# One program for the mean and the gated layer of a four-layer graph network, with the gated layer's normalisation in chunks

### What does this kernel compute?

```python
h = maximum(layernorm(x), 0); x = x + elu(attention(h, adj))        # layer 0, 8 heads
h = maximum(layernorm(x), 0)                                        # layer 1, "mean"
agg = mask @ h / maximum(deg, 1)
x = x + relu(concat([h @ W_self + b_self, agg @ W_nb + b_nb]) @ W_comb + b_comb)
state = maximum(layernorm(x), 0)                                    # layer 2, "gated"
for _ in range(5):
    a_in, a_out = A @ (state @ in_W.T + in_b), A.T @ (state @ out_W.T + out_b)
    a = concat([a_in, a_out, state])
    r, z = sigmoid(a @ r_W.T + r_b), sigmoid(a @ z_W.T + z_b)
    h_hat = tanh(concat([a_in, a_out, r * state]) @ h_W.T + h_b)
    state = (1 - z) * state + z * h_hat
x = x + tanh(state @ o1_W.T + o1_b) @ o2_W.T + o2_b
h = maximum(layernorm(x), 0); x = x + hard_attention(h, adj)        # layer 3
```

### What was edited?

The mean and the gated layer share one block; each engine runs its part of the mean layer and then that of the gated layer. The gated layer's normalisation (`NodeStream`) runs in four groups of four tiles, woven into the mean layer's queues, and its transposes are placed between the mean layer's sums and outputs. The gated layer's first sums are cut into quarters of four node tiles. All four chunks of degrees are summed in the attention layer, after the last head's products, through two PSUM banks. The mean layer's fp16 parts lie in another part of SBUF, and the gated weights are read back once the mean layer's sums are done. The computation is otherwise the same.

```diff
@@ attention_layer
+    degrees = DegreeRows(c, "a", tuple(range(NC)), 0)
 (TensorE, after the heads)
+            pe.wait_ge(evacuated, PSUM_BANKS + BANKS * (H - 1))
+            degrees.tensor(pe)
 (ScalarE, in the loop over four groups g, after the group's Exp)
+                degrees.keep(act, g)
@@ DegreeRows.tensor
         for n, j in enumerate(self.chunks):
+            bank = self.bank + n % self.banks
+            if n >= self.banks:
+                pe.wait_ge(self.kept, n - self.banks + 1)
...
+    def keep(self, act, n):
+        act.wait_ge(self.made, n + 1)
+        j = self.chunks[n]
+        self.nc.scalar.activation(self.rows[0:34, j * CH:(j + 1) * CH], self.c.psum[0:34, self.bank + n % self.banks, :],
+                                  ACT.Copy).then_inc(self.kept, 1)
@@ class NodeStream(NodeValues), new, GROUP = 4
+    def stats(self, dve, g, x_made):
+        for t in tiles:
+            dve.wait_ge(x_made, t + 1)
+            nc.vector.bn_stats(self.stats_of[:, t, :], self.x[:, t, :]).then_inc(self.stats_ready, 1)
...
+    def turns(self, pe, g):
+        for t in range(self.GROUP * g, self.GROUP * (g + 1)):
+            pe.wait_ge(self.low, t + 1)
+            pe.wait_ge(self.high, t + 1)
+            if t >= 2:
+                pe.wait_ge(self.kept_dve if t % 2 else self.kept_act, t // 2)
+            for k in range(4):
+                last = self.nc.tensor.transpose(self.c.bank16(6 + t % 2)[:, k * P:(k + 1) * P],
+                                                self.sp[:, t, k * P:(k + 1) * P], self.c.ident[:, :])
+            last.then_inc(self.turned, 1)
@@ mean_layer, TensorE
-            degrees.tensor(pe)
             nodes.tensor(pe)
...
-            pe.wait_ge(degrees.kept, 2)
             sums_of(1)
...
-            for j in range(NC):
-                if j and j + 1 < NC:
-                    sums_of(j + 1)
-                outputs(j)
+        outputs(0)
+        sums_of(2)
+        stream.turns(pe, 0)
+        outputs(1)
+        sums_of(3, range(0, NT // 2))
+        outputs(2)
+        sums_of(3, range(NT // 2, NT))
+        stream.turns(pe, 1)
+        outputs(3)
@@ mean_layer, VectorE
+        low_parts(0)
+        low_parts(1)
+        outputs(0)
+        stream.stats(dve, 0, x_made)
+        stream.lows(dve, 0)
+        low_parts(2)
+        stream.keeps(dve, 0, 1)
+        outputs(1)
+        stream.stats(dve, 1, x_made)
+        stream.lows(dve, 1)
+        outputs(2)
+        stream.stats(dve, 2, x_made)
+        low_parts(3)
+        stream.lows(dve, 2)
+        stream.keeps(dve, 1, 1)
+        outputs(3)
+        stream.stats(dve, 3, x_made)
+        stream.lows(dve, 3)
+        stream.keeps(dve, 2, 1)
+        stream.keeps(dve, 3, 1)
@@ mean_layer, ScalarE
+        high_parts(0)
+        high_parts(1)
+        stream.deviation(act, 0)
+        stream.highs(act, 0)
+        high_parts(2)
+        stream.keeps(act, 0, 0)
+        stream.deviation(act, 1)
+        stream.highs(act, 1)
+        stream.deviation(act, 2)
+        high_parts(3)
+        stream.highs(act, 2)
+        stream.keeps(act, 1, 0)
+        stream.deviation(act, 3)
+        stream.highs(act, 3)
+        stream.keeps(act, 2, 0)
+        stream.keeps(act, 3, 0)
@@ gated_layer, TensorE
-            degrees.tensor(pe)
-            nodes.tensor(pe)
-            nodes.ready(pe)
-            sums_of(0, list(range(NT)))
+        for g, tiles in enumerate((range(0, 4), range(4, 8), range(8, 12), range(12, 16))):
+            if g >= 2:
+                nodes.turns(pe, g)
+            pe.wait_ge(nodes.low, 4 * (g + 1))
+            pe.wait_ge(nodes.high, 4 * (g + 1))
+            sums_of(0, list(tiles))
+        nodes.ready(pe)
```

More of the change, by code:

```diff
@@ L33 @@
 KB = 1024
+class Shared:
+    pass
 class Count:
@@ new lines, in sync @@
+    def sync(sp):
+        for m, name in enumerate(("L1_WsT", "L1_WnT")):
+            sp.dma_start(mid[:, m], dram[name].rearrange("(t p) f -> p t f", p=P)).then_inc(w_loaded, 16)
+        sp.dma_start(comb, dram["L1_Wc"].rearrange("(t p) f -> p t f", p=P)).then_inc(w_loaded, 16)
+        for m, name in enumerate(("L1_bs", "L1_bn")):
+            sp.dma_start(b_col[:, FT * m:FT * (m + 1)], dram[name]).then_inc(w_loaded, 16)
+        sp.dma_start(bias, dram["L1_bc"].partition_broadcast(P)).then_inc(w_loaded, 16)
+        sp.wait_ge(summed, FT * NC)
+        sp.dma_start(S.weights.all, S.parts_dram).then_inc(reloaded, 16)
+        sp.wait_ge(reloaded, 16)
@@ new lines, in tensor, with sums_of, outputs @@
+    def tensor(pe):
+        nodes.tensor(pe)
+        nodes.ready(pe)
+        def sums_of(j, tiles=range(NT)):
+            banks = [2 * (j % 2), 2 * (j % 2) + 1]
+            if j >= 2:
+                pe.wait_ge(low, 2 * (j - 1))
+            neighbour_sums(nc, c, pe, nodes.sp, [a_cols], banks, j, list(tiles), summed)
+        def outputs(j):
+            pe.wait_ge(high, 2 * (j + 1))
+            pe.wait_ge(low, 2 * (j + 1))
+            for q in range(CH // P):
+                t = j * (CH // P) + q
+                if t >= 2:
+                    pe.wait_ge(x_made, t - 1)
+                for m in range(2):
+                    n = 0
+                    for k in range(FT):
+                        for a, b in PARTS3:
+                            st = (nodes.st[:, 2 * a + k, t * P:(t + 1) * P] if m == 0 else
+                                  sums[:, j % 2, k, a, q * P:(q + 1) * P])
+                            mm = nc.tensor.matmul(c.psum[:, 4 + t % 2, m * D:(m + 1) * D], st, vp[b][:, FT * m + k, :],
+                                                  start=(n == 0), stop=(n == 5))
+                            n += 1
+                mm.then_inc(out_made, 1)
+        sums_of(0)
+        pe.wait_ge(w_loaded, 96)
+        for m in range(2):
+            for k in range(FT):
+                for o in range(FT):
+                    mm = nc.tensor.matmul(c.psum[:, 5 + m, k * D:(k + 1) * D], mid[:, m, o, k * P:(k + 1) * P],
+                                          comb[:, FT * m + o, :], start=(o == 0), stop=(o == FT - 1))
+        mm.then_inc(v_made, 1)
+        pe.wait_ge(rep_made, 4)
+        for k in range(4):
+            mm = nc.tensor.matmul(c.psum[:, 7, 0:D], b_rep[:, k, :], comb[:, k, :], start=(k == 0), stop=(k == 3))
+        mm.then_inc(bias_made, 1)
+        sums_of(1)
+        pe.wait_ge(v_kept, 1)
+        pe.wait_ge(bias_kept, 1)
+        split.ready(pe)
+        outputs(0)
[7 more added lines that the diff above has]
+        outputs(3)
@@ new lines, in vector, with low_parts, outputs @@
+    def vector(dve):
+        link = Chain(dve, chain)
+        nodes.vector(dve)
+        def low_parts(j):
+            for b in range(FT):
+                dve.wait_ge(high, 2 * j + b + 1)
+                nc.vector.scalar_tensor_tensor(sums[:, j % 2, b, 1, :], c.psum[:, 2 * (j % 2) + b, :], 1.0 / STATE_SCALE,
+                                               sums[:, j % 2, b, 0, :], ALU.mult, ALU.subtract).then_inc(low, 1)
+        dve.wait_ge(w_loaded, 96)
+        for k in range(4):
+            nc.vector.tensor_copy(b_rep[:, k, :], b_col[:, k:k + 1].broadcast_to([P, P])).then_inc(rep_made, 1)
+        dve.wait_ge(v_made, 1)
+        nc.vector.tensor_copy(v32, c.psum[:, 5:7, :].rearrange("p b n -> p (b n)")).then_inc(v_kept, 1)
+        dve.wait_ge(v_kept, 1)
+        split.vector(dve)
+        dve.wait_ge(bias_made, 1)
+        nc.vector.tensor_tensor(bias, c.psum[:, 7, 0:D], bias, ALU.add).then_inc(bias_kept, 1)
+        link(nc.vector.tensor_scalar(r_deg, S.degree[:, :], 1.0, None, ALU.max))
+        link(nc.vector.reciprocal(r_deg, r_deg))
+        nc.vector.tensor_scalar(r_deg, r_deg, split.plain, None, ALU.mult).then_inc(deg_ready, 1)
+        dve.wait_ge(bias_kept, 1)
+        dve.wait_ge(deg_ready, 1)
+        def outputs(j):
+            for q in range(CH // P):
+                t = j * (CH // P) + q
+                dve.wait_ge(out_made, t + 1)
+                if t >= 2:
+                    dve.wait_ge(x_made, t - 1)
+                nc.vector.scalar_tensor_tensor(y[:, t % 2, :], c.psum[:, 4 + t % 2, 0:D], split.unscale, bias,
+                                               ALU.mult, ALU.add).then_inc(y_made, 1)
+                dve.wait_ge(y_made, 2 * t + 1)
+                nc.vector.scalar_tensor_tensor(y[:, t % 2, :], c.psum[:, 4 + t % 2, D:2 * D], r_deg[:, t:t + 1],
+                                               y[:, t % 2, :], ALU.mult, ALU.add).then_inc(y_made, 1)
+                dve.wait_ge(y_made, 2 * t + 2)
+                nc.vector.scalar_tensor_tensor(x[:, t, :], y[:, t % 2, :], 0.0, x[:, t, :], ALU.max,
+                                               ALU.add).then_inc(x_made, 1)
+        stream.begin(dve)
+        low_parts(0)
[18 more added lines that the diff above has]
+        stream.keeps(dve, 3, 1)
@@ new lines, in gpsimd, with scalar, high_parts @@
+    def gpsimd(pool):
+        split.gpsimd(pool)
+    def scalar(act):
+        nodes.scalar(act)
```

(309 more changed lines are left out.)

441 lines of the change are left out of this document (61 added, 380 removed).

### What did one profiled run look like?

One profiled execution on the slowest core, in us unless ns is written; L12 is line 12 of the kernel. 1 busy time (PEld: TensorE's weight loads), 2 busy tenths in 40 slices (PEclk: granted clock), 3 DMA queues, 4 the chain that ended last, 5 costly groups with the idle time before them and its releaser, 6 DMA issues. The chain is left out here.

```text
span 2097.8 us, 35267 instructions
## 1 busy us (share of the span) xinstructions
PE 1814.8 (87%) x14464; PEld 996.3 (47%) x14464; DVE 1025.9 (49%) x1771; ACT 868.4 (41%) x895; POOL 349.3 (17%) x81
## 2 busy tenths in 40 slices
PE   5369997598999999999999999999999477777776
PEld 4249897254444444444444444444444334444444
DVE  5779987736022212222122212221222869999997
ACT  5649984302111321122112211221113357888887
POOL 1000000000000000000000000000000008999996
PEclk9579999699999999999999999999999689999999
DMA  8411110200000000000000000000000050000000
GB/s 305 175 67 43 44 43 2 89 1 4 1 0 1 1 1 1 1 1 1 1 1 1 1 1 1 1 1 1 0 1 1 16 121 4 9 5 5 8 5 8
DMA packets 17264, 50.72 MB, mean 24 GB/s; under 512 B 3689, under 2 KB 11497, under 8 KB 13801
## 3 DMA queue, kind: packets, MB, share of 16 engines
q1 hardware_dynamic: 17136, 48.85, 6.9%
HBM read 36.91 MB, written 5.64 MB: 20 GB/s over the span
## 5 line engine op out<-in xcount | busy, mean ns | idle before, releaser
L900 PE MATMUL psum<-arena 128*128 128x512 fp8e4 x2816 | 615.4, 380 | 9.6 <-DVE arena L1383 7.5
L1276 PE MATMUL psum<-arena 128*128 128x512 f16 x2160 | 487.0, 380 | 0.0
L900 PEld LDWEIGHTS psum<-arena 128*128 128x128 f16 x2816 | 275.4, 98 | 342.3 <-issue 14.7
L1793 DVE CUSTOM_DVE_ANT_0 arena<-psum,arena 128x1024 f32<-128x1024 f32 x256 | 313.3, 1252 | 29.8 <-issue 24.6
L1276 PEld LDWEIGHTS psum<-arena 128*128 128x128 f16 x2160 | 201.5, 98 | 253.7 <-issue 27.2
L1383 DVE SCALAR_TENSOR_TENSOR arena<-psum,arena 128x512 f16<-128x512 f32 x80 | 55.3, 692 | 458.7 <-ACT arena L1473 458.7
L1840 POOL TENSOR_SCALAR arena<-arena 128x2048 uint8<-128x2048 f32 x48 | 260.8, 5441 | 90.0 <-DVE arena L1793 89.7
L403 POOL PARTITION_ALL_REDUCE scales<-scales x5 | 1.8, 358 | 1577.6 <-DVE scales L385 1577.6
L1482 ACT ACTIVATE arena<-psum,arena,scales 128x512 f32<-128x512 f32 x120 | 93.3, 777 | 368.6 <-PE psum L1276 368.6
L1683 PE MATMUL psum<-arena 128*128 128x512 f16 x512 | 155.5, 390 | 94.1 <-DVE arena L1793 89.3
L1473 ACT ACTIVATE arena<-psum 128x512 f16<-128x512 f32 x80 | 47.8, 597 | 386.4 <-PE psum L900 386.4
(11 more groups left out here) (191 smaller groups left out, 1677.9 us busy)
## 6 DMA issues: line engine op xcount, KB each, us to landing
arena<-in_adj_dram SPq DMA_DIRECT2D x16, 1024.0 KB, 6.4
arena<-s_rows_dram SPq DMA_DIRECT2D x8, 1024.0 KB, 4.8
arena<-arena SPq DMA_DIRECT2D x48, 128.0 KB, 2.3
parts_dram<-arena SPq DMA_DIRECT2D x1, 3392.0 KB, 11.5
arena<-parts_dram SPq DMA_DIRECT2D x1, 3392.0 KB, 13.5
arena<-in_L_WgT_dram SPq DMA_DIRECT2D x1, 2304.0 KB, 14.7
arena<-in_x_dram SPq DMA_DIRECT2D x1, 2048.0 KB, 10.4
out_dram<-arena SPq DMA_DIRECT2D x16, 128.0 KB, 1.7
```

The costliest lines, as they stand in the source:

```text
L900: mm = nc.tensor.matmul(c.psum[:, bank, :], values[:, j, k * P:(k + 1) * P], moving[b // FT][:, j, chunk * CH:(chunk + 1) * CH], start=(j ...
L1276: mm = nc.tensor.matmul(bank, mp[b][:, k, g * P:(g + 1) * P], mov, start=False, stop=(last and n == total))
L1793: nc.vector.tensor_tensor_reduce(scores[:, k % 4, at], c.psum[:, 2 * half:2 * half + 2, :].rearrange("p b n -> p (b n)"), mask[:, (k // H) ...
```

### How fast was the old version?

| what | us |
|---|---|
| median of 3 runs | 2102.03 (2100.78 to 2102.46) |
| profiled execution | 2099.71 |
| its span in the profile | 2097.8 |
| TensorE matmuls busy | 1814.8 (87%) |
| VectorE busy | 1025.9 (49%) |
| ScalarE busy | 868.4 (41%) |
| GpSimd busy | 349.3 (17%) |

### What did the forecast say?

TensorE was taken to bound the recurrent loop but stand still ahead of it. 15 to 17 us gained there, less 2.5 to 3.5 us lost around the attention tail, net about 13.5 us: 2088.5 us, range 2083.5 to 2094.

### Did it help?

| | before | after |
|---|---|---|
| median of four runs, us | 2101.61 (2100.78 to 2102.46) | 2080.34 (2079.24 to 2081.47) |
| span of the profiled execution, us | 2097.8 | 2078.0 |

The change makes the kernel 21.3 us faster; the ratio is 0.99, 95% interval 0.9885 to 0.9915. First the head of the page of the changed kernel: the span, then busy time (share of the span) and instructions of each engine.

A forecast was written before the change was run, and what follows sets the result against it.

The forecast's parts named there:

- The attention tail: End of the attention layer: four degree chunks, 31.5 us, fill 30.6 us of TensorE idle; 2.5 to 3.5 us lost in all.
- The seam: Between the mean layer and the loop's first sums: 27.9 us become about 12 us, 15 to 17 us gained.
- The turns: Transposes left on TensorE's path: four of about 3 us, 11 to 12 us, plus some delay of the last outputs.
- the normalisation of a group would hide behind TensorE's sums: First three groups: about 4 us plus 2 us on VectorE each, under 7 or 14 us of sums; little waiting.
- The last group: Fourth group of four tiles: normalisation covered by the first two quarters of the loop's first sums, 14 us.
- the degree sums at the seam merely filled idle time: Ahead of the loop: 15.7 us of degree sums only fill TensorE's wait for VectorE's normalisation.
- The way to slower: In-order queues fail to overlap: four groups hold TensorE 9 us each, 36 us replace 27.9; 2113 us; chance of slower 0.04.

### Why the direction was right and the size wrong

The main cause is the one that was forecast: between the mean layer's last matmul and the first sums of the gated layer's loop lay 29.4 us, in which VectorE normalised all 16 tiles and TensorE only filled the wait with degree sums and then transposed. Now no gap is left there, and the transposes with the waits for their copies take 9.4 us, spread over four places. With one block and the moved degrees, but the normalisation left whole, the kernel was only 3.8 us faster; the overlap brings the other 17.5 of the 21.3 us. The time, 2080.34 us, lies below the 2088.5 us that were forecast and below their range (2083.5 to 2094), because two terms of the sum were mis-sized.

- **The attention tail, forecast as 2.5 to 3.5 us lost, was no loss at all.** The step that failed was to price four degree chunks at 31.5 us, 3 us more than the tail had room for, from rows in which TensorE had just come out of an idle (30.6 us ahead of the first two chunks, 3.3 us ahead of the others). In those rows it was granted 0.88 and 0.89 of its clock. Straight behind the attention products it was granted 1.00, and the four chunks took 27.80 us. The last copy of degree rows ended at 383.4 us, before VectorE's last addition at 383.8, and the mean layer began 0.5 us later than before, not 3. Its transposes then started 1.9 us earlier (at 399.16 instead of 401.05): no longer behind degree sums, they gave back 2.4 us, where 1 us had been forecast. They took 1.2 us longer at the lower clock, and the first sums, which were expected to lose perhaps 1 us, took 1.1 us less. So those sums ended 1.8 us earlier in all, an error of 4 to 5 us. The Trainium skill's page "TensorE: Matmul & The Clock Gate" says under "What's actually happening" that "the default state is throttled, and activity releases the throttle"; the trace agrees, with 1.00 behind the products and 0.50 in the transposes behind 16 us of idle.
- **The seam, forecast as 15 to 17 us gained, gave 19.2 us.** From the end of the mean layer's third chunk of sums to the end of the loop's first sums it was 88.74 us (466.25 to 554.99) and is 69.57 us (464.44 to 534.01). The 27.9 us had been counted from VectorE's last addition to x; TensorE's own last matmul ended 1.5 us before it, and in the changed kernel TensorE goes on without waiting for that addition. The turns (a group's transposes with the waits for their copies) were forecast at 11 to 12 us with some delay of the mean layer's outputs; they took 9.4 us, since only two of the four meet a queue that is late. The outputs lost 0.8 us, but not by waiting: the last 48 output matmuls were busy 7.28 us at a granted clock of 0.79, where they had taken 5.64 us at 1.00, and the outputs before them took 0.4 us less.
- **That the normalisation of a group would hide behind TensorE's sums, with little waiting left, held.** The last group was forecast to be covered by the first two quarters of the loop's sums. Its low parts were done at 510.7 us, 6 us before these ended and 14.6 us before TensorE asked for them (525.3). With all groups put behind the mean layer the kernel still gained 18.4 us, and with the loop's first sums in one piece behind all turns 12.6 us: one exposed group costs 6.4 to 7.1 us of waiting, a hidden one 0.6 to 2.6 us.
- **That the degree sums at the seam merely filled idle time held, and it is why the two halves of the change belong together.** With the degree sums moved alone the kernel gained 3.0 us. With the weaving alone, half of the degree sums left ahead of the mean layer and half put behind the first quarter of the loop's sums, it gained 6.2 us, since 13.9 us of them then lay between two stretches of sums. Both together gave 21.3 us.
- **The way to slower, each group holding TensorE for 9 us of normalisation and turn, did not show:** the longest turn of the changed kernel took 3.96 us.

### What carries over to other kernels?

Work that fills an engine's idle time looks free, and is, until something takes the idle away: move it into another idle slot in the same change, and expect neither half to show the gain alone. Where a layer must wait for a whole normalisation, cut the first consumer into pieces and normalise piece by piece; one side of the seam suffices for most of it (18.4 or 12.6 of 21.3 us here), and the price is the one piece that has nothing beside it. Price a matmul by rows with the same neighbour ahead of it, busy or idle, not by rows of the same shape alone.

### What did the runs show of the hardware?

The same 512-column degree matmul took 0.217 us behind busy TensorE and 0.248 us on average over 64 of them behind 30.6 us of idle; the ratio, 0.876, is the granted clock of that stretch, 0.88. The DMA traffic there (0.85 of the engines, 293 GB/s) had no visible part in it: in the kernel with the weaving alone, which left half of the degree sums ahead of the mean layer, the same 64 matmuls took 15.90 us at a clock of 0.87 with a DMA share of 0.25, against 15.86 us. The Trainium skill's page "TensorE: Matmul & The Clock Gate" gives 215.7 ns back to back for 512 columns at the full clock, in its section "Wait — 56ns, not 53.3ns?"; the trace agrees within one per cent.

Unexpected was that an idle ahead of the transposes went with faster sums behind them. In the two kernels that summed degrees until the mean layer's transposes began, the transposes started at a granted clock of 1.00 (eight in 0.61 us), fell to the lower level half way (eight in 1.01 us), and the first sums took 16.40 and 16.43 us. In the five with the idle there, the transposes were slow throughout and the sums took 15.32 to 15.51 us. The granted clock of the sums, 0.85 and 0.84 against 0.90 to 0.91, carries the difference. The weights' transfer does not go with it: its share of the DMA engines just ahead was 0.85 and 0.25 in two kernels with slow sums, 0.72 and 0.25 in two with fast ones. Why the higher level comes back sooner behind the idle, no run here tells.

The mean layer's last output matmuls show the clock once more: in the three kernels with a turn of transposes and its 2.4 us wait just ahead of them, 48 of them were busy 7.2 to 7.4 us (granted 0.77 to 0.79), in the four without it 5.64 us (granted 1.00). The DMA engines were up to 0.84 busy in the three and up to 0.59 in the four, and the busy time follows the granted clock (5.64 of 7.28 us is 0.77); whether the wait or the transfer comes with the lower clock, no run here tells.
